# First attention of a four-layer kernel: from pairs of heads on doubled fp32r strips to sets of four heads on 32-row strips

**Trace summary.** One profiled execution on the slowest core, in us unless ns is written; L12 is line 12 of the kernel. 1 busy time (PEld: TensorE's weight loads), 2 busy tenths in 40 slices (PEclk: granted clock), 3 DMA queues, 4 the chain that ended last, 5 costly groups with the idle time before them and its releaser, 6 DMA issues.

```text
span 150.6 us, 2501 instructions; the slowest of 8 cores (147.5 to 150.6 us)
## 1 busy us (share of the span) xinstructions
PE 136.6 (91%) x852; PEld 107.8 (72%) x852; DVE 88.4 (59%) x211; ACT 84.1 (56%) x187; POOL 35.1 (23%) x55
## 2 busy tenths in 40 slices
PE   7907989999996967999999999999899999999992
PEld 7807488895743735788788878884678888888881
DVE  0494657932589644467474657434656787878721
ACT  3163679656479652354455242559747767676420
POOL 6093000019600000325562390068000000000000
PEclk9995699996999999999999999999999999999999
DMA  2999999999999999999944340000000000000001
GB/s 42 237 331 317 335 313 340 339 335 325 314 347 346 333 338 321 328 342 276 330 172 138 104 179 4 0 2 0 0 0 7 0 0 0 0 4 0 0 0 35
DMA packets 6332, 25.74 MB, mean 171 GB/s; under 512 B 944, under 2 KB 1456, under 8 KB 6064
## 3 DMA queue, kind: packets, MB, share of 16 engines
q1 hardware_dynamic: 6320, 25.58, 52.5%
HBM read 25.45 MB, written 0.13 MB: 170 GB/s over the span
## 4 chain that ended last, share of the span: by engine, by line
PE 77%; DVE 12%; DMA 3%; ACT 3%; issue 2%; SPq 1%; DVEq 0%
PE pair_bank L1145 15%; PE pair_bank L1170 9%; PE pair_bank L1022 8%; PE pair_bank L1081 5%; PE pair_bank L910 4%; PE pair_bank L1010 4%; PE pair_bank L1041 4%; DMA c_sb<-consts 3%; PE pair_bank L1055 3%; PE pair_bank L1099 3%; PE pair_bank L810 3%; PE pair_bank L1065 2%; PE pair_bank L1159 2%; PE pair_bank L900 2%; PE pair_bank L819 2%
## 5 line engine op out<-in xcount | busy, mean ns | idle before, releaser
L558 POOL TENSOR_TENSOR own_cos<-own_cos,partner_sin 128x384 f32<-128x384 f32 x7 | 7.0, 996 | 34.4 <-DVE partner_sin L1362 34.4
L1022 PE MATMUL pair_bank<-q_heads,query_raw 128*96 128x128 f32 (+2 forms) x80 | 13.0, 291 | 1.4 <-DVE partner_sin L1362 0.9
L1022 PEld LDWEIGHTS pair_bank<-q_heads,query_raw 128*96 128x96 f32 (+2 forms) x80 | 8.9, 146 | 5.5 <-issue 2.2
L1428 DVE TENSOR_TENSOR act_u<-silu,pair_bank 128x256 f32<-128x256 f32 x16 | 6.7, 421 | 9.2 <-ACT silu L781 9.2
L713 ACT ACTIVATE probs_all<-pair_bank,lneg 128x256 f32<-128x256 f32 x16 | 6.7, 473 | 7.2 <-DVE lneg L1370 7.2
L1357 DVE TENSOR_TENSOR own_cos<-pair_bank,c_sb 128x384 f32<-128x384 f32 x8 | 4.5, 558 | 10.7 <-PE pair_bank L1022 10.7
L577 ACT ACT_TABLE_LOAD x8 | 10.3, 1283 | 0.8 <-PEq L1503 0.7
L781 ACT ACTIVATE silu<-pair_bank 128x256 f32<-128x256 f32 (+1 forms) x17 | 6.2, 374 | 7.5 <-PE pair_bank L1145 7.5
L390 POOL TENSOR_TENSOR own_low<-own_quads,w_high 128x256 fp32r<-128x256 f32 x12 | 8.4, 725 | 8.6 <-ACT w_high L753 8.6
L791 ACT COPY actT<-pair_bank 128x256 f32<-128x256 f32 x16 | 6.0, 374 | 5.6 <-PE pair_bank L1159 5.6
L1010 PE MATMUL pair_bank<-hT,query_raw 128*128 128x128 f32 x64 | 8.5, 276 | 0.6 <-DVE hT L1344 0.6
(11 more groups left out here) (233 smaller groups left out, 350.9 us busy)
## 6 DMA issues: line engine op xcount, KB each, us to landing
fold_raw<-fold_w SPq DMA_DIRECT2D x8, 576.0 KB, 16.5
fold_raw<-experts SPq DMA_DIRECT2D x6, 768.0 KB, 18.0
query_raw<-query_w SPq DMA_DIRECT2D x8, 448.0 KB, 19.5
own_quads<-experts SPq DMA_DIRECT2D x4, 768.0 KB, 18.8
query_raw<-experts SPq DMA_DIRECT2D x4, 768.0 KB, 6.8
w_raw<-w SPq DMA_DIRECT2D x2, 1024.0 KB, 9.2
w_raw<-experts SPq DMA_DIRECT2D x2, 768.0 KB, 10.4
par<-params SPq DMA_DIRECT2D x1, 640.0 KB, 22.6
```

The costliest lines, as they stand in the source:

```text
L558: nc.gpsimd.tensor_tensor(own_cos[p % 2][:], own_cos[p % 2][:], partner_sin[p % 2][:], ALU.add).then_inc(roped, 1)
L1022: last = nc.tensor.matmul(bank[2][lo:hi, f * P:(f + 1) * P], w[:, at:at + hi - lo], q[:, j], start=True, stop=True)
L1428: own(nc.vector.tensor_tensor(act_u[n % 2][:], silu[n % 2][:], bank[n % 3][:, QI:2 * QI], ALU.mult))
```

**Starting point.**

| | us |
|---|---|
| median of 3 runs (lowest, highest) | 152.89 (152.36, 153.02) |
| the profiled execution | 152.42 |
| its span, slowest core (core 5, granted clock 0.966) | 150.6 |
| its span, fastest core (core 1, granted clock 0.998) | 147.5 |
| TensorE matmuls, busy | 136.6 (91%) |
| VectorE, busy | 88.4 (59%) |
| ScalarE, busy | 84.1 (56%) |
| GpSimd, busy | 35.1 (23%) |

**Task.**

```python
x = x + tanh(g_xattn[0]) * L0_xattn(layernorm(x), ctx, ctx)      # the change acts here
x = x + tanh(g_ffn[0])   * L0_ffn(layernorm(x))                  # ternary weights, quantised activations
x = x + tanh(g_xattn[1]) * L1_xattn(layernorm(x), ctx)           # 16 latent heads
x = x + tanh(g_ffn[1])   * L1_ffn(layernorm(x))                  # 64 experts, top 8

def L0_xattn(q, k, v):       # q: 128 rows of a core x 256; k, v: 256 x 64; 16 heads of 16, 4 key heads
    q, k = rms_norm(q, q_norm_w), rms_norm(k, k_norm_w)          # then split in heads
    q, k = rope(q), rope(k)
    scores = einsum("bgnqd,bgkd->bgnqk", q, k) / sqrt(16)
    attn = softmax(where(causal, scores, -1e30))
    return einsum("bgnqk,bgkd->bgnqd", attn, v) @ w_out.T
```

**Change tried.** Queries and keys stay float32, each head on a strip of 32 rows (16 used, 16 zero). Four heads, one of each key head, make a set; four sets instead of eight pairs. Four matmuls, each on its own 32 rows of TensorE and into its own bank, give the scores of a set. One VectorE instruction for each head adds the mask, writes the negated result to SBUF and leaves its minimum as the bias of the exponential. The value product has the values as its stationary operand (32 columns for each head) and the turned probabilities as the moving one, so that it gives the transposed result; a second product with ones gives the sums in the same layout. The transposes of the result fall away, and the rows of w_out are ordered on the host to match. The norm weights are multiplied into the normalised values instead of into the rotation tables. The rotation tables, 96 columns, are loaded ahead of the identity and the mask; ctx and the parameters come through ScalarE's DMA queue. The folds stand at other points: 5 instead of 7 before w_out, 6 instead of 4 in the norm behind it. Warm-up matmuls use a bf16 tile of ones.

```diff
-FOLDED = {"pair 2": 0, "pair 3": 1, "pair 4": 2, "pair 5": 3, "pair 6": 4, "pair 7": 5, ..., "attn": 6, "oT": 7, "norm": 11, "aT": 12, "h1": 14, "gelu": 14, "turned": 15, "y": 16}
+FOLDED = {"set 1": 0, "set 2": 1, "set 3": 2, "set 4": 4, "attn": 5, "norm": 11, "aT": 12, "h1": 14, "gelu": 14, "turned": 15,
+          "y": 16}
-WARM = {"start": 20, "attn": 3, "oT": 0, "norm": 1, "gelu": 4, "y": 5, "router": 10}
+WARM = {"start": 24, "set 1": 0, "attn": 3, "norm": 1, "gelu": 4, "y": 5, "router": 10}
...
-            sp.dma_start(ctx_sb[:], ctx.rearrange("(i p) d -> p i d", p=P)).then_inc(ctx_in, 16)
             sp.dma_start(x_sb[:], x).then_inc(x_in, 16)
-            sp.dma_start(par[:, 0:PARAMS_EARLY], params[:, 0:PARAMS_EARLY]).then_inc(par_in, 16)
-            sp.dma_start(c_sb[:, 0:CONSTS_EARLY], consts[:, 0:CONSTS_EARLY]).then_inc(c_in, 16)
+            sp.dma_start(c_sb[:, 0:CONSTS_ROPE], consts[:, 0:CONSTS_ROPE]).then_inc(rope_in, 16)
+            sp.dma_start(c_sb[:, CONSTS_ROPE:CONSTS_EARLY], consts[:, CONSTS_ROPE:CONSTS_EARLY]).then_inc(c_in, 16)
...
# ScalarE
+            act.dma_start(ctx_sb[:], ctx.rearrange("(i p) d -> p i d", p=P)).then_inc(ctx_in, 16)
+            act.dma_start(par[:, 0:PARAMS_EARLY], params[:, 0:PARAMS_EARLY]).then_inc(par_in, 16)
...
             def exps(s):
-                act.wait_ge(negmax_ready, s + 1)
...
-                for j in range(2):
-                    h = 2 * s + j
-                    last = nc.scalar.activation(probs[s % 4][:, j], bank[s % 3][:, j * T:(j + 1) * T], ACT.Exp,
-                                                bias=negmax[:, h:h + 1])
-                last.then_inc(exp_done, 1)
+                for g in range(GROUPS):
+                    at = GROUPS * s + g
+                    act.wait_ge(negmax_ready, at + 1)
+                    nc.scalar.activation(set_probs[s % 2][:, g], masked[s % 2][:, g], ACT.Exp, bias=negmax[:, at:at + 1],
+                                         scale=-1.0).then_inc(exp_done, 1)
...
# TensorE
             def scores(s):
...
-                nc.tensor.matmul(bank[s % 3], ident_bf[:], mask[:].rearrange("p j t -> p (j t)"), start=True, stop=False)
-                nc.tensor.matmul(bank[s % 3], qT[:, s], keys_a[:, s // 2].rearrange("p j t -> p (j t)"),
-                                 start=False, stop=True).then_inc(scores_ready, 1)
+                for g in range(GROUPS):
+                    last = nc.tensor.matmul(bank[g][:, 0:T], qT[strip(g), s], keysT[strip(g)], start=True, stop=True)
+                last.then_inc(scores_ready, 1)
...
             def values(s):
...
-                for j in range(2):
-                    h = 2 * s + j
+                for part in range(2):
                     for k in range(KT):
-                        last = nc.tensor.matmul(bank[6][:, h * VW:(h + 1) * VW], probsT[s % 4][:, j, k],
-                                                v_ones[:, k, h // (QH // GROUPS)], start=(k == 0), stop=(k == KT - 1))
+                        for g in range(GROUPS):
+                            stationary = v_strips[:, k, n, g] if part == 0 else one_strips[:, n]
+
+                            last = nc.tensor.matmul(bank[6][strip(g), part * P:(part + 1) * P], stationary,
+                                                    set_probsT[n][:, g, k], start=(n == 0 and part == 0 and k == 0),
+                                                    stop=(n == 1 and k == KT - 1), skip_group_check=True)
                 last.then_inc(pv_done, 1)
...
+            scores(0)
+            for s in range(SETS + 1):
+                if s < SETS:
+                    turn_probs(s, 0)
+                    if s + 1 < SETS:
+                        scores(s + 1)
+                    turn_probs(s, 1)
+                if s >= 1:
+                    values(s - 1)
+                    folds(f"set {s}")
...
# VectorE
+                for g in range(GROUPS):
+                    at = GROUPS * s + g
+
+                    nc.vector.tensor_tensor_reduce(masked[s % 2][:, g], bank[g][:, 0:T], const("causal"), -1.0, -NEG,
+                                                   ALU.add, ALU.min, accum_out=negmax[:, at:at + 1]).then_inc(negmax_ready, 1)
...
+            def normalise_sets(c):
+                dve.wait_ge(pv_done, 2 * c + 2)
+                own(nc.vector.reciprocal(psum_inv[:], bank[6][:, P:2 * P]))
+                nc.vector.tensor_tensor(oT[:, c], bank[6][:, 0:P], psum_inv[:], ALU.mult).then_inc(oT_sb, 1)
...
+            for s in range(SETS):
+                maxima(s)
+                evacuate_pT(s)
+                if s == 2:
+                    normalise_sets(0)
+                if s in (1, 2):
+                    w2_absolutes(s - 1)
+                if s >= 2:
+                    copy_folds(f"set {s}")
```

More of the change, by code:

```diff
@@ L37 @@
 ROUND = 12582912.0
[L40 to L43, removed]
+QH, HD, GROUPS = 16, 16, 4
+SETS = QH // GROUPS
+STRIP = 2 * HD
 HID = 1024
@@ L168 @@
 FOLDS = HP * len(FOLD_KINDS)
-FOLDED = {"pair 2": 0, "pair 3": 1, "pair 4": 2, "pair 5": 3, "pair 6": 4, "pair 7": 5, "pair 8": 5, "pair 9": 5, "pair 10": 5, "attn": 6, "oT": 7, "norm": 11, "aT": 12, "h1": 14, "gelu": 14, "turned": 15, "y": 16}
+FOLDED = {"set 1": 0, "set 2": 1, "set 3": 2, "set 4": 4, "attn": 5, "norm": 11, "aT": 12, "h1": 14, "gelu": 14, "turned": 15,
+          "y": 16}
 POINTS = list(FOLDED)
-FOLD_BANKS = (3, 7)
-SPARE_BANKS = {"norm": (4, 5), "aT": (4, 5), "h1": (1, 6), "gelu": (1, 6), "turned": (1, 6)}
-WARM = {"start": 20, "attn": 3, "oT": 0, "norm": 1, "gelu": 4, "y": 5, "router": 10}
+FOLD_BANK = (7, 7, 3, 7, 3, 7, 4, 5, 3, 7, 4, 5, 6, 1, 3, 7)
+WARM = {"start": 24, "set": 1, "attn": 3, "norm": 1, "gelu": 4, "y": 5, "router": 10}
 def folds_before(point):
@@ L181, in folds_before @@
     return FOLDED[POINTS[n - 1]] if n else 0
[L184 to L189, removed]
 def last_fold_in(bank, end=FOLDS):
-    return max((n for n in range(end) if fold_bank(n) == bank), default=None)
+    return max((n for n in range(end) if FOLD_BANK[n] == bank), default=None)
 def at_step(i, stage):
@@ L333, in flamingo_core @@
             rkr, rk = rsb("rkr", [P, 1 + KT]), rsb("rk", [P, 1 + KT])
-            ck0, sk0 = rsb("ck0", [P, KT, GROUPS, HD]), rsb("sk0", [P, KT, GROUPS, HD])
-            cq0, sq0 = rsb("cq0", [P, QH, HD]), rsb("sq0", [P, QH, HD])
             qrot, qtmp = rsb("qrot", [P, QH, HD]), rsb("qtmp", [P, QH, HD])
[L337 to L341, removed]
+            q_strips, qT = rsb("q_strips", [P, SETS, GROUPS, STRIP]), rsb("qT", [P, SETS, P])
+            k_strips, keysT = rsb("k_strips", [P, KT, GROUPS, STRIP]), rsb("keysT", [P, T])
+            masked = [rsb(f"masked{n}", [P, GROUPS, T]) for n in range(2)]
+            v_strips, one_strips = rsb("v_strips", [P, KT, 2, GROUPS, STRIP]), rsb("one_strips", [P, 2, STRIP])
+            psum_inv = rsb("psum_inv", [P, P])
             oT = rsb("oT", [P, KD, P])
@@ L478, in _ @@
             own = OwnSteps(g, pool_own)
+            nc.gpsimd.memset(filler[:], 1.0).then_inc(ones_ready, 1)
             nc.gpsimd.memset(ones[:], 1.0).then_inc(ones_ready, 1)
[L481 to L487, removed]
+            nc.gpsimd.memset(k_strips[:], 0.0).then_inc(strips_zero, 1)
+            nc.gpsimd.memset(q_strips[:], 0.0).then_inc(strips_zero, 1)
             hw = HD // 2
-            kw = param("kw").rearrange("p (g d) -> p g d", d=HD)
+            kw = param("kw").unsqueeze(1).broadcast_to([P, KT, DC])
             c0k = const("cos0k").rearrange("p (i d) -> p i d", d=HD)
             s0k = const("sin0k").rearrange("p (i d) -> p i d", d=HD)
-            by_tile = lambda a: a.unsqueeze(1).broadcast_to([P, KT, GROUPS, a.shape[-1]])
             by_group = lambda a: a.unsqueeze(2).broadcast_to([P, KT, GROUPS, a.shape[-1]])
[L494 to L498, removed]
+            grouped = lambda a: a[:].rearrange("p i (g d) -> p i g d", d=HD)
             g.wait_ge(ctx_in, 16)
@@ L508, in _ @@
+            g.wait_ge(rope_in, 16)
+            nc.gpsimd.tensor_tensor(grouped(kr), grouped(kn), by_group(c0k), ALU.mult)
             for lo, other in ((0, hw), (hw, 0)):
-                last = nc.gpsimd.tensor_tensor(ktmp_g[:, :, lo:lo + hw], kn_g[:, :, other:other + hw],
-                                               sk_g[:, :, lo:lo + hw], ALU.mult)
+                last = nc.gpsimd.tensor_tensor(grouped(ktmp)[:, :, :, lo:lo + hw], grouped(kn)[:, :, :, other:other + hw],
+                                               by_group(s0k[:, :, lo:lo + hw]), ALU.mult)
@@ new lines, in _ @@
+            nc.gpsimd.tensor_tensor(k_strips[:, :, :, 0:HD], grouped(kr), grouped(ktmp), ALU.add).then_inc(kr_ready, 1)
+            own(nc.gpsimd.memset(v_strips[:], 0.0))
+            own(nc.gpsimd.memset(one_strips[:], 0.0))
+            for n in range(2):
+                nc.gpsimd.tensor_copy(v_strips[:, :, n, :, n * HD:(n + 1) * HD], ctx_sb[:].rearrange("p i (g d) -> p i g d", d=HD)
```

(149 more changed lines are left out.)

173 lines of the change are left out of this document (65 added, 108 removed).

**Predicted.** One chain bounds the kernel up to the new x, nearly all on TensorE from 15.11 us; the rest moves with x. 152.9 - 5 (start) - 6.3 (loop) + 2.5 (given back) = about 144; said 144.5, range 141.0 to 149.5 us.

**Effect.** New time over old: 1.0151, so slower.

The changed kernel took 155.38 us (median, 153.84 to 155.65) against 152.74 for the kernel before (median of ten executions). The ratio is 1.0151, 95% interval 1.0116 to 1.0186: slower by 1.5%, where 144.5 us was forecast. A few executions in which one die was disturbed (171.64 us before, 167.33 and 164.35 in two experiments) are in the medians, but not in the ratios. In the diff above the new WARM line should have the key "set", with 1; nothing reads it.

The account below looks back on a forecast made before the run.

Parts of the forecast that it names:

- forecast to shrink from 24.7 to 18.4 us: Loop of the first attention: four sets, 2 us for weight sums and 4 for filling and tail, 6.3 us less.
- The start, forecast 5 us earlier: Before the loop: x no longer waits for the large constants, splits and most copies go; scores at about 10, not 15.11.
- Strips overlap: Score and value matmuls in the loop: row and column strips work at once, values costing about 1 us a set.
- The strongest rival of the forecast: Strips don't overlap: scores 1.7 and values 3.4 us a set, loop 27 us, time about 154; no chance of its own given.
- 3.1 us a set: Loop: time of one four-head set with handoffs, with TensorE needing about 3 us for it.
- 4 us for filling, the last values, normalising and w_out: Loop: the 4 us added to four sets and 2 us of weight sums, making 18.4 us.
- Some clock: Whole kernel: an unsized loss of clock, named beside the 2.5 us given back; sum about 144, forecast 144.5 us.
- 2.5 us given back behind x: Two more folds in the norm, and the weight scale with rounding and signs: together about 2.5 us lost.
- The weight scale with rounding and signs: Said to come close to the path now; with two more norm folds, part of about 2.5 us given back.

**Why the prediction was wrong.**

The main cause of the measured outcome is the loop of the first attention. It was forecast to shrink from 24.7 to 18.4 us and grew on the slowest core to 28.65 (from the first scores at 10.35 to the new x at 39.00; 24.9 before by the same measure). The four-head sets form a chain of handoffs in which TensorE sits idle (1.1 to 1.2 us ahead of the turns of each of the first three sets). VectorE's program order adds a stall ahead of the fourth set, where the gap is 2.7 us, and TensorE loses its clock behind the gaps. Filling the gaps with empty matmuls alone took the kernel from 155.4 to 150.7 us; doing the fourth set's maxima before a normalisation and a weight sum alone took it to 151.3.

The 28.65 us divide by what the experiments gave back. With the clock kept by empty matmuls the loop takes 24.45 us on every core, so the clock costs the slowest core 4.2 us. With the maxima's order mended as well it takes 22.8, so the stall costs 1.6. The last 4.4 us above the forecast of 18.4 are in the sum itself: its tail was put too short.

The spans of the two slowest cores, 150.6 before and 152.9 after, divide so: start 4.55 us less, loop 3.75 more (28.65 against 24.9), from the new x to the end of the feed-forward stage 2.8 more, the rest 0.3 more; that makes the measured 2.3.

Step by step:

- **The start, forecast 5 us earlier: nearly right.** The first scores start at 10.35 instead of 14.90 us on the slowest cores, 4.55 us earlier; by the median of the eight cores it is 3.9 (14.2 to 10.3). The products that built the rotation tables and the fp32r splits went. What is still waited for is the transfer of the parameters, which held GpSimd, with the keys, up by 0.73 us.
- **Strips overlap, forecast from a pair of 64-row strips: right.** At full clock the 16 value matmuls of a set take 1.05 us, where one after the other was put at 3.4, and four score matmuls are busy 0.71 where 1.7 was put. The strongest rival of the forecast, strips that don't overlap, is thereby out, and its time (154) was nearly met for other reasons. Nor does its own sum make 154: with a loop of 27 instead of 24.7 us, 5 us less at the start and 2.5 more behind x it is 152.7. The Trainium skill's page "TensorEngine Tiling (Array Packing)", section "Key Properties", says that tiles operate independently and can load weights and multiply in parallel; the trace agrees.
- **3.1 us a set: right where nothing else stands in the way, and no measure of the loop.** At full clock the scores of successive sets start at 10.50, 13.07, 16.22 and 20.41 us, 2.6, 3.15 and 4.2 apart. The last has a weight sum on VectorE and one on ScalarE in it. The three intervals make 9.9 us, less than the 10.3 that were summed for them with one of the two weight sums.
- **4 us for filling, the last values, normalising and w_out: mis-sized, and this is the step that failed most by arithmetic.** From the fourth set's scores to the new x 8.1 us were forecast (a set's 3.1, the 4, and 1 for the other weight sum). With the maxima's order mended and at full clock it took 12.9 (20.31 to 33.21). TensorE does there, one after the other, the last turns, the values of three sets, five folds, the weights' sum, three warm-up matmuls and w_out; a fold takes 0.6 to 0.9 us. The forecast had counted the folds in the period of a set, but all five that stand before w_out are behind the fourth set's scores. As written the tail took 16.1 on a core that lost its clock only there (20.41 to 36.50).
- **The stall that the forecast didn't see.** VectorE runs its program in order. The fourth set's scores were ready from 21 us, and their maxima began at 25.12, behind a wait for the value product (1.58 us), a reciprocal (0.96), a product (0.29) and a weight sum (1.21). With the maxima first they began at 21.09. The exponentials gained only 1.74 us, as ScalarE had a weight sum and a copy in the same place. The forecast's sum had no term for what stands between two sets' maxima on VectorE but the length of a weight sum.
- **The reciprocal wasn't priced.** The new layout has the sums spread over 128x128 elements instead of 128x16, and the reciprocal of them takes 0.96 us instead of 0.26, twice in the loop. A product of the same size takes 0.29. The second reciprocal costs no time: with it done earlier, the new x came no sooner (4.76 us behind the weight scale either way). The first is a part of the stall. The Trainium skill, "VectorE: DVE Perf Modes", section "First, the fixed hardware budget", says that the reciprocal is an iterative divide with a repeat count of 8. That would make it dearer than a simple operation of its size, and the trace agrees, with 0.96 against 0.29.
- **"Some clock": far too small.** The sum made about 144 us and 144.5 was said, so it was given about half a us; the empty matmuls gave 4.7 back. From 15 to 20 us the slowest core had a granted clock of 0.50, the 1.2 GHz level, and the turns of half a set were busy 1.11 us where they are 0.66 at 1.00. A kernel that makes TensorE's work smaller and its waits more frequent can lose by the clock what it saves. The Trainium skill, "TensorE: Matmul & The Clock Gate", section "What's actually happening", puts it so: throttled is the default and activity releases the throttle. That agrees: empty matmuls alone brought all eight cores to 0.999 and above.
- **2.5 us given back behind x: right in size, partly for another reason.** The stage from the new x to the next grew from 12.0 to 14.8 us. 2 us of it are the folds: six of them stood in front of the turning of the activations, the fifth waiting 1.47 us for a bank whose copy stands behind the norm on VectorE. With two moved behind it, the time from the start of the rounding to the start of that turning fell from 2.7 to 0.4 us and the kernel took 152.9. The weight scale with rounding and signs, the reason that was named beside it, held the norm up by 0.2 us (its idle before the step).

With the maxima's order mended, two folds moved behind the turning of the activations and the clock kept by twelve empty matmuls, all at once, the kernel took 147.76 us, 3.3 above the forecast. There the loop takes 22.8 us (10.6 to 33.4 on the slowest core) against the forecast 18.4; the tail accounts for it. It is also hardly shorter than the loop before on a core that kept its clock (22.9 us, from 13.41 to 36.35 us on core 1). So the sets as built save TensorE work (its value products are busy 5.1 us at full clock instead of 7.7) but hardly any time in the loop. What the mended kernel gains over the one before comes from the start and from the clock.

What stays open: which gap decides when the clock falls. Cores with the same schedule fell at different points (core 3 in the turns of its first set, core 0 only in the fourth set; cores 1, 6 and 7 fell in the first two sets and not again behind the gap of 2.7 us), and no run separates the cause. The tail wasn't tried with the folds behind w_out: with the last normalisation done earlier, the result was ready 1.5 us before TensorE came to it, which is an estimate of what is to be had there.

**What to carry to other kernels.**

A stage summed as "sets times period" has a head and a tail; write the tail out instruction by instruction for each engine in program order, with all that shares the stage (here folds and weight sums), before you believe the sum. When work is moved off TensorE, look at the gaps that it leaves and at the granted clock of every core: a few empty matmuls in a known gap are a cheap test of what the clock costs. On an in-order engine put what a long chain waits for first, and what waits for another engine behind it.

**What the runs showed of the hardware.**

- Four float32 matmuls on 32-row strips into four banks (8 records of 128 stationary and 256 moving columns) are busy 0.71 us at a granted clock of 1.00 and 1.24 at 0.50.
- A masked maximum with its full result written to SBUF (L1192, 128x256) takes 0.42 us and a read of the accumulator 0.08; four of them start 0.35 us apart.
- The granted clock in the stretches can't be taken as it stands at the very start. On core 3 of the changed kernel it says 1.00 from 0 to 5 us, yet the weight loads of the 128x512 bf16 warm-up matmuls start 0.43 us apart until 5.6 us, and then 12 of them take 2.47 us, 0.21 apart.
- Twenty empty 128x512 bf16 matmuls in gaps of 1.1 to 2.7 us kept TensorE at 0.999 or above on all eight cores, where without them each core fell to 0.50 at least once between 11 and 31 us.
